# Running cross-attention and quantised-FFN tiles in one straight-line stage with shared PSUM banks

## The edit

The attention loop and the FFN loop become one stage. Each engine's calls are written out one by one, without a loop, in an order that mixes attention calls of later tiles with FFN calls of earlier ones. Semaphore waits become constants, and starting credits go away. The helpers that copied a tile to a fixed place (`x_now` on GpSimd, `tile_bn`, `tile_scale` and `y_s` on VectorE) go away with the loop. Banks are shared: 2 and 3 by scores and gate, 4 and 5 by transposed probabilities, up and the rounding sizes, 6 by values and down, 7 by the two bf16 transposes. Two passes of the token quantisation move to ScalarE. The layer norm ahead of the stage is done in halves, and the output leaves in three parts (tiles 0 to 3, 4 to 6, 7) instead of two.

```diff
 @block.tensor
-            scores_of(0, 0, 0)
-            queries_of(0, 0, range(4))
-            with pe.Fori(0, TILES // 2 - 1) as turn:
...
-            with pe.Fori(0, TILES - 2) as i:
-                gate_and_up(i + 2)
-                down(i)
+            def bank_free(users, mine, n=1):
+                for name in users:
+                    if issued[name]:
+                        pe.wait_ge(s[name], issued[name])
+                issued[mine] += n
+            def scores_of(t):
+                bank_free(("s_taken", "ff_in"), "s_taken")
...
+            def gate_of_tokens(t):
+                pe.wait_ge(s["xT8_done"], t + 1)
+                bank_free(("s_taken", "ff_in"), "ff_in")
+                halves_of_tokens(t, 0)
+            def up_of_tokens(t):
+                bank_free(("pT_done", "ff_read"), "ff_read")
+                if t:
+                    pe.wait_ge(s["t_done"], t)
+                halves_of_tokens(t, 1)
...
+            scores_of(3)
             transpose_tokens(1)
+            queries_of(3, 3)
+            transpose_hidden(0)
+            transpose_probs(2)
+            queries_of(4, 0)
+            gate_of_tokens(1)
+            up_of_tokens(1)
+            values_of(2)
+            scores_of(4)
+            queries_of(4, 1, 2, 3)
+            down(0)
+            scores_of(5)
...
 @block.vector
+            def scale_of_tokens(t):
+                dve.wait_ge(s["rstd_x2"], t + 1)
+                link(nc.vector.tensor_scalar(x[:, t, :], x[:, t, :], mv[:, t, 0:1], tile_rs[:, t % 2:t % 2 + 1], ALU.subtract, ALU.mult))
+                link(nc.vector.tensor_tensor(x_in[:, t % 2, :], x[:, t, :], up_mask[:, :], ALU.mult))
+                link(nc.vector.tensor_reduce(tile_inv[:, t % 2:t % 2 + 1], x_in[:, t % 2, :], axis=AX.X, op=ALU.max, apply_absolute_value=True))
+                link(nc.vector.tensor_scalar(xscale[:, t:t + 1], tile_inv[:, t % 2:t % 2 + 1], 1.0 / FP8_MAX, None, ALU.mult))
+                nc.vector.reciprocal(tile_inv[:, t % 2:t % 2 + 1], xscale[:, t:t + 1]).then_inc(s["x_scaled"], 1)
+            def round_tokens(t):
+                dve.wait_ge(s["x_size_ready"], 2 * t + 2)
+                link(nc.vector.scalar_tensor_tensor(x_in[:, t % 2, :], x_size[:, t % 2, :], LEAST_ADDED, x_in[:, t % 2, :], ALU.max, ALU.add))
+                nc.vector.scalar_tensor_tensor(qx[:, t, :], x_size[:, t % 2, :], LEAST_ADDED, x_in[:, t % 2, :], ALU.max, ALU.subtract).then_inc(s["x_quant"], 1)
...
+            take_scores(3)
+            add_epsilon(3)
+            take_gate(1)
+            take_up(1)
+            scale_scores(3)
+            add_attention(2)
+            scale_of_hidden(1)
+            scale_of_tokens(2)
+            round_hidden(1)
+            take_scores(4)
+            softmax(3)
...
 @block.scalar
+            mean_squares(4, 0)
+            silu_of(1)
+            exponential(3)
+            scale_hidden(1)
+            mean_squares(4, 1)
+            scale_tokens(2)
+            mean_squares(4, 2, 3)
+            take_tokens(2)
+            take_transposed_probs(3, 0)
...
+            exponential(4)
+            silu_of(2)
...
+            exponential(5)
+            silu_of(3)
```

More of the change, by code:

```diff
@@ L313, in _ @@
             o = out.rearrange("b s d -> (b s) d").rearrange("(i p) d -> p i d", p=P)
-            for half in range(2):
-                tiles = slice(half * TILES // 2, (half + 1) * TILES // 2)
-                sp.wait_ge(s["out_done"], (half + 1) * TILES // 2)
+            for tiles in OUT_PARTS:
+                sp.wait_ge(s["out_done"], tiles.stop)
                 sp.dma_start(o[:, tiles, :], x[:, tiles, :]).then_inc(s["stored"], 16)
-            sp.wait_ge(s["stored"], 32)
+            sp.wait_ge(s["stored"], 16 * len(OUT_PARTS))
         @block.gpsimd
@@ L461, in tile_rstd @@
[L461 to L473, removed]
@@ new lines, in product @@
+            def product(t):
+                pool.wait_ge(s["ff_gate"], t + 1)
+                pool.wait_ge(s["ff_read"], t + 1)
+                if t:
+                    pool.wait_ge(s["t_in_ready"], t)
+                pool.tensor_tensor(prod, gate_s[:, t % 2, :], up_s[:, t % 2, :], ALU.mult).then_inc(s["prod_done"], 1)
+            query_rstd(0)
+            query_rstd(1)
+            tile_rstd(0)
+            query_rstd(2)
+            product(0)
+            tile_rstd(1)
+            query_rstd(3)
@@ new lines, in _ @@
+            product(1)
+            tile_rstd(2)
+            query_rstd(4)
+            product(2)
+            tile_rstd(3)
+            query_rstd(5)
+            product(3)
+            tile_rstd(4)
+            query_rstd(6)
+            product(4)
+            tile_rstd(5)
+            query_rstd(7)
+            product(5)
+            tile_rstd(6)
+            tile_rstd(7)
+            product(6)
+            product(7)
+            for turn, tiles in enumerate(OUT_PARTS):
+                rstd("eps5", "rstd_out", turn + 1, tiles)
@@ L687, in mean_squares @@
                     ins.then_inc(s["q_squared"], 1)
[L689 to L709, removed]
@@ L733, in take_hidden, with exponential @@
[L733 to L738, removed]
+            def exponential(t):
+                act.wait_ge(s["s_shifted"], t + 1)
+                nc.scalar.activation(shift[:, t % 2, :, :], shift[:, t % 2, :, :], ACT.Exp).then_inc(s["s_exp"], 1)
@@ new lines, in take_transposed_probs, with scale_tokens @@
+            def take_transposed_probs(t, half):
+                if t >= 2:
+                    act.wait_ge(s["attn_psum"], t - 1)
+                act.wait_ge(s["pT_psum"], 2 * t + half + 1)
+                nc.scalar.activation(pT[:, t % 2, 4 * half:4 * half + 4, :], ps[:, 4 + half, :].rearrange("p (a b) -> p a b", b=P),
+                                     ACT.Identity).then_inc(s["pT_done"], 1)
+            def scale_tokens(t):
+                act.wait_ge(s["x_scaled"], t + 1)
+                nc.scalar.activation(x_in[:, t % 2, :], x_in[:, t % 2, :], ACT.Identity, scale=tile_inv[:, t % 2:t % 2 + 1]).then_inc(s["x_size_ready"], 1)
+                act.wait_ge(s["x_size_ready"], 2 * t + 1)
+                nc.scalar.activation(x_size[:, t % 2, :], x_in[:, t % 2, :], ACT.Abs, scale=ROUND_AT).then_inc(s["x_size_ready"], 1)
@@ new lines, in take_hidden @@
+            def take_hidden(t):
+                act.wait_ge(s["t_psum"], t + 1)
+                if t:
+                    act.wait_ge(s["y2_psum"], t)
+                nc.scalar.activation(t_fp8T, hidden_T.rearrange("p (a b) -> p a b", b=P), ACT.Identity).then_inc(s["tT_done"], 1)
+            mean_squares(0, 0, 1, 2, 3)
+            mean_squares(1, 0, 1)
+            exponential(0)
+            mean_squares(1, 2, 3)
+            take_transposed_probs(0, 0)
+            take_transposed_probs(0, 1)
@@ L739, in _ @@
+            mean_squares(2, 0, 1)
+            exponential(1)
+            scale_tokens(0)
+            mean_squares(2, 2, 3)
+            take_transposed_probs(1, 0)
+            take_transposed_probs(1, 1)
+            take_tokens(0)
+            exponential(2)
+            silu_of(0)
+            mean_squares(3, 0)
+            scale_hidden(0)
+            scale_tokens(1)
+            mean_squares(3, 1, 2)
             take_tokens(1)
-            scale_row(0)
-            gate_of(1, 1)
+            mean_squares(3, 3)
@@ L742, in _ @@
             take_hidden(0)
[L743 to L747, removed]
-            scale_row(TILES - 1)
-            take_hidden(TILES - 1)
+            take_transposed_probs(2, 0)
+            take_transposed_probs(2, 1)
+            mean_squares(4, 0)
+            silu_of(1)
+            exponential(3)
@@ new lines, in _ @@
+            scale_hidden(1)
[4 more added lines that the diff above has]
+            take_transposed_probs(3, 0)
+            take_transposed_probs(3, 1)
+            mean_squares(5, 0)
+            exponential(4)
+            silu_of(2)
+            mean_squares(5, 1, 2)
+            scale_hidden(2)
+            take_hidden(1)
+            scale_tokens(3)
+            mean_squares(5, 3)
+            take_tokens(3)
@@ new lines, in _ @@
+            take_transposed_probs(4, 0)
+            take_transposed_probs(4, 1)
+            take_hidden(2)
+            mean_squares(6, 0)
+            exponential(5)
+            silu_of(3)
+            mean_squares(6, 1, 2)
+            scale_hidden(3)
+            mean_squares(6, 3)
+            scale_tokens(4)
+            take_transposed_probs(5, 0)
+            take_tokens(4)
+            take_transposed_probs(5, 1)
+            exponential(6)
+            silu_of(4)
+            mean_squares(7, 0)
@@ new lines, in _ @@
+            take_hidden(3)
+            mean_squares(7, 1)
+            scale_hidden(4)
+            scale_tokens(5)
+            mean_squares(7, 2, 3)
+            take_tokens(5)
+            take_transposed_probs(6, 0)
+            take_transposed_probs(6, 1)
+            silu_of(5)
+            take_hidden(4)
```

(283 more changed lines are left out.)

331 lines of the change are left out of this document (102 added, 229 removed).

## The program it belongs to

```python
# cross-attention, 16 heads of 128, 64 keys for each of 4 batches
q = rmsnorm((x @ Wq).reshape(B, Sq, H, D), gq)
k = rmsnorm((ctx @ Wk).reshape(B, Skv, H, D), gk)
attn = softmax(einsum("bqhd,bkhd->bhqk", q, k) * scale, axis=-1)
x = layernorm(x + einsum("bhqk,bkhd->bqhd", attn, v).reshape(B, Sq, H * D) @ Wo)
# FFN 256 -> 704 -> 256; qlinear rescales each row to +-448, rounds to fp8
qx, sx, sc = reorder_quantize(x, up_reorder_index)
t = silu(qlinear(qx, sx, sc, w_gate)) * qlinear(qx, sx, sc, w_up)
qt, st, sct = reorder_quantize(t, down_reorder_index)
x = layernorm(x + qlinear(qt, st, sct, w_down))
```

## Baseline

| what | value |
|---|---|
| median of the timed runs | 739.64 us |
| the profiled execution, its own time | 742.04 us |
| span of its profile | 740.3 us |
| TensorE matmul busy, whole span | 601.6 us (81%) |
| VectorE busy, whole span | 480.3 us (65%) |
| ScalarE busy, whole span | 371.2 us (50%) |
| GpSimd busy, whole span | 321.0 us (43%) |
| granted TensorE clock up to 640 us (last fast slice) | 0.9 to 1.0 in nearly every slice |
| granted TensorE clock from 680 us on | 0.50 |

### Its profile

The page is one execution under the profiler, slowest core; times in us unless marked ns, Lnnn a source line. Parts: engine busy times, 40 slices in busy tenths (PEclk is TensorE's granted clock), DMA queues, the critical chain, the costliest instruction groups (busy, mean ns, idle before and its releaser), DMA issues.

```text
span 740.3 us, 11054 instructions
## 1 busy us (share of the span) xinstructions
PE 601.6 (81%) x3587; PEld 463.5 (63%) x3587; DVE 480.3 (65%) x751; ACT 371.2 (50%) x819; POOL 321.0 (43%) x255
## 2 busy tenths in 40 slices
PE   2997348787877789899999999899799999945652
PEld 1457147676866677698888888798346555532321
DVE  2686789999899976724444324324544677786995
ACT  4640849999899954522232213115254455323341
POOL 3802038999799996124222442441123222302221
PEclk9997759999999999999999999999999999975555
DMA  6000523111111206504443324115100000000001
GB/s 243 0 29 0 182 80 137 54 58 58 43 58 48 54 15 214 212 31 149 150 148 146 105 78 141 37 29 197 45 0 1 0 0 0 0 0 1 0 0 57
DMA packets 16937, 51.85 MB, mean 70 GB/s; under 512 B 2673, under 2 KB 8562, under 8 KB 15106
## 3 DMA queue, kind: packets, MB, share of 16 engines
q1 hardware_dynamic: 14066, 41.92, 15.8%
q0 software_dynamic: 2688, 7.34, 3.2%
q10 hardware_dynamic: 144, 2.10, 0.7%
HBM read 46.44 MB, written 4.92 MB: 69 GB/s over the span
## 4 chain that ended last, share of the span: by engine, by line
PE 50%; DVE 18%; ACT 12%; POOL 8%; DMA 6%; issue 5%; SPq 1%; DVEq 0%; POOLq 0%; ACTq 0%
PE ps L1545 10%; PE ps L1605 7%; PE ps L1553 7%; POOL arena L381 5%; ACT arena L558 5%; DVE arena L896 5%; PE ps L1280 4%; ACT arena L569 4%; PE ps L1595 4%; DMA moe_out<-arena,result_now 3%; PE ps L1624 3%; PE ps L1402 2%; PE ps L1568 2%; PE ps L1444 2%; DVE x L1215 2%
## 5 line engine op out<-in xcount | busy, mean ns | idle before, releaser
L381 POOL TENSOR_TENSOR arena<-arena 128x1024 f32<-128x1024 f32 x64 | 151.2, 2374 | 19.3 <-DVE arena L896 14.5
L896 DVE TENSOR_TENSOR_SCAN arena<-arena,ps 128x1024 f32<-128x1024 f32 x64 | 146.0, 2285 | 11.3 <-POOL arena L381 7.9
L1545 PEld LDWEIGHTS ps<-arena 128*128 128x128 f32 x924 | 106.1, 192 | 7.8 <-issue 4.2
L1545 PE MATMUL ps<-arena 128*128 128x128 f32 x924 | 107.4, 276 | 3.4 <-DVE arena L1031 2.7
L1359 PE MATMUL ps<-ident,arena 128*128 128x128 f32 x512 | 68.6, 278 | 30.5 <-ACT arena L569 21.3
L558 ACT ACTIVATE arena<-arena,a_neg 128x510 f32<-128x510 f32 x128 | 84.5, 708 | 4.5 <-DVE arena L896 4.4
L569 ACT ACTIVATE arena<-arena,b_tok 128x512 f32<-128x512 f32 x128 | 84.4, 708 | 3.3 <-DVE arena L887 3.3
L1359 PEld LDWEIGHTS ps<-ident,arena 128*128 128x128 f32 x512 | 55.0, 141 | 43.8 <-ACT arena L569 41.8
L657 ACT ACTIVATE arena<-ps 128x256 f32<-128x256 f32 x63 | 24.1, 383 | 111.4 <-PE ps L1545 111.2
L1377 PE MATMUL ps<-ident,arena 128*128 128x128 f32 x512 | 66.5, 273 | 0.5 <-POOL arena L381 0.5
L1553 PE MATMUL ps<-arena 128*128 128x256 f32 x252 | 59.5, 387 | 0.0
(11 more groups left out here) (281 smaller groups left out, 1044.7 us busy)
## 6 DMA issues: line engine op xcount, KB each, us to landing
arena<-in_w_moe SPq DMA_DIRECT2D x8, 2176.0 KB, 8.8
arena<-c_dram SPq DMA_DIRECT2D x32, 256.0 KB, 3.1
arena<-in_w_o ACTq DMA_DIRECT2D x1, 2048.0 KB, 8.5
arena<-in_w_qT SPq DMA_DIRECT2D x1, 2048.0 KB, 11.0
arena<-moe_out SPq DMA_DIRECT2D x4, 512.0 KB, 5.6
arena<-in_w_q SPq DMA_DIRECT2D x1, 2048.0 KB, 12.1
x<-in_x SPq DMA_DIRECT2D x1, 1024.0 KB, 5.8
arena<-in_w_in SPq DMA_DIRECT2D x1, 1024.0 KB, 7.8
```

What stands on the lines that cost most here:

```text
L381: pool.tensor_tensor(in_chunks(hC[:, unit % 2, :]), in_chunks(h[:, unit % 2, :]), c_bc[:, m % C_BUFS, :].unsqueeze(1).to_broadcast([P, 2, ...
L896: nc.vector.tensor_tensor_scan(h[:, k, :], dA[:, k, :], ps[:, 2 * k:2 * k + 2, :].rearrange("p a b -> p (a b)"), 0.0, ALU.mult, ALU.add).t ...
L1545: ins = nc.tensor.matmul(ps[:, bank, c * P:(c + 1) * P], w13[:, k, chunk * P:(chunk + 1) * P], xT[:, k, :], start=(k == 0), stop=(k == KD ...
```

## A guess before measuring

The prediction took TensorE, nearly balanced with VectorE, to bound the merged stage from about 530 us: 530 + 134 of TensorE work + 5 fill + 12 stalls + 19 drain = 700 us, with 685 to 717 us holding it 8 times in 10.

## On the chip

Change in run time: -4.3%.

The changed kernel takes 708.77 us, the median of 4 runs (705.70 to 709.27), against 739.81 us for the kernel before, measured beside it. The ratio is 0.9569, with a 95% interval of 0.9538 to 0.9599: 31 us less, or 4.3%. The profiled execution took 709.26 us, its span is 707.5 us.

What follows compares the result with a forecast made beforehand.

Steps and rivals of the forecast that it cites:

- Two stages with different limits: Attention stage and FFN stage: TensorE sets the pace at 14.63 us a tile, then VectorE at 6.7 us a tile.
- The two engines nearly balanced: Merged stage, eight tiles: TensorE needs 134 us, VectorE 129 us, so neither hides the other's waits.
- 5 us of fill and 12 us of stalls: Merged stage: 5 us added for fill, 12 us for stalls from fixed orders and shared banks.
- The prediction's route to a slower kernel: Merged stage: shared banks and round trips stall both engines 9 us a tile, about 745 us; chance of slower 0.03.
- 19 us of drain: After the last tile's attention: product, scaling, rounding, down, sum, norm and store take 19 us.
- VectorE beside GpSimd's product: FFN work: a VectorE sum of 0.44 us takes 1.89 us while GpSimd multiplies, already counted in 6.7 us a tile.
- Table loads: ScalarE in the merged stage: alternating Exp and SiLU cost some 9 loads of 1.28 us, on an engine under half busy.

## Afterwards

### Why the prediction was right, and where it was off

The prediction was 700 us, in a range of 685 to 717; measured were 708.8 us, against 739.8 us before. Its direction, its mechanism and most of its size held. Two terms of its sum were off in opposite directions, and the 8.8 us are what was left of them.

**Main cause.** The 31 us come from the order of the calls, which runs FFN tiles behind the attention tiles of a saturated TensorE. With every other part of the change kept and only the calls put back in the order attention first, FFN after, the kernel took 741.2 us, as much as the kernel before (740.9 us in the same series). With the mixed order and the same memory allocation it took 708.1 us. Unrolled calls, constant waits, dropped copies, ScalarE passes, the norm in halves and the three-part store together gave nothing that can be measured in the old order. In the mixed order one of them was tried alone: with the scaling and sizing of the tokens back on VectorE the kernel took 711.9 us against 708.8, a difference that the runs don't settle.

**Two stages with different limits.** The prediction read attention as bound by TensorE (14.63 us a tile) and the FFN as bound by VectorE (6.7 us a tile). That held. In the changed kernel TensorE was busy in 114.2 us of the first 115 us of the merged stage at the full clock, and VectorE's busy time there rose from 69.2 to 87.7 us. In the kernel with the old order VectorE was again busy in 39.9 of 43.0 us of the FFN stage, and a tile again took 7.20 us, though TensorE's clock was 0.70 instead of 0.50. The Trainium skill, "Perfetto Trace Analysis", section "Optimization Strategy", names this case: where the most contended engine changes from regime to regime, interleaving the regimes can help. The rows agree, with 741.2 us apart and 708.1 us mixed.

**The two engines nearly balanced, 134 us of TensorE work against 129 us of VectorE work.** This held roughly: from 530 us to the end TensorE was busy for 146.0 us, part of it at a lower clock, and VectorE for 133.0 us. Relieving one of them alone brought little, as a near balance would have it. Taking 1.0 us a tile off VectorE (a maximum over 8 keys instead of 64) left the time at 708.75 us, with TensorE still full. Taking 1.7 us a tile off TensorE (half the sum of two query groups left out) moved its last query matmul by 3.9 us of 13.8 us and the median by 1.9 us, and waits for ScalarE and VectorE opened. That 1.9 us is within the spread of the runs (704.9 to 709.9 us); the span, 704.7 against 707.5 us, points the same way. VectorE was busy in only 87.7 of the first 115 us, so the limit that came next is probably made of round trips between the engines as well; no run separates the two.

**5 us of fill and 12 us of stalls.** This term was too large. Attention ended at 674.9 us where the sum had 681. From 530 us to there TensorE was idle for 8.6 us instead of 17, and only 0.9 us of that fell before 652 us. Its busy time was 136.4 us, near the 134 of the sum, although the matmuls of the last FFN tiles were still to come; part of it ran at a lower clock. The prediction's route to a slower kernel was 9 us of stalls a tile from shared banks and long round trips, and that did not come. With the rounding sizes moved out of the shared banks the kernel took 708.1 us, and the span shortened by 1.5 us.

**19 us of drain: the mis-sized term.** It counted one FFN tile after the last tile's attention (product, scaling, rounding, down, sum, norm and store). Measured are 32.6 us, from 674.9 us to the end of the span at 707.5 us. Two whole tiles stood there, and the sum of tile 5 as well: VectorE first reads tile 6's gate result (676.3 us), then tile 7 is quantised, tile 6 is rounded, and only at 687.3 us is tile 7's up result read. So FFN work in the written order lags attention by about two tiles. That each tile's long path through scores, softmax, values and rounding makes this lag necessary is likely but not shown, since no run had another mixed order. The drain was 13.6 us longer and the end of attention 6.1 us earlier than in the sum, which makes the miss of 7.5 us in the span. The other 1.3 us are the difference between span and timed median.

**VectorE beside GpSimd's product.** The prediction said that this cost was already in its 6.7 us a tile. On average that was fair, but in the drain two slowed passes stand in the chain of waits: a 128x256 multiply of 0.43 us took 1.78 us at 678.4 us, and a 128x4 addition of 0.17 us took 1.50 us at 688.6 us. GpSimd's products ran beside them, 1.7 us each:

```profile
678.22 1.71 POOL L462 TENSOR_TENSOR arena<-arena 128x704 f32<-128x704 f32 x1 [1.32 <-ACT arena L718]
688.38 1.67 POOL L462 TENSOR_TENSOR arena<-arena 128x704 f32<-128x704 f32 x1 [8.46 <-DVE arena L1207]
```

Together the two slowed passes are 2.7 us longer than usual; what the drain would be without them no run shows. The Trainium skill, "SBUF — State Buffer", section "SBUF: two separate sides", describes one pair of ports that GpSimd shares with VectorE passes that have two inputs in SBUF or run in a two-port mode; whoever starts first holds it for its whole instruction. The times agree: the slow passes start 0.2 us after the products and end 0.3 us and 0.02 us behind them. The multiply has two inputs in SBUF; in which mode the addition, with one input, ran is not in the trace.

**Table loads.** About nine were predicted, at 1.28 us each. The trace has ten of them before Exp and SiLU, against four in the kernel before. Some stand in the chain of waits, as at 571.4 and 643.2 us, where TensorE had other matmuls to do; no run removed them, so what they cost is open.

### What to carry to other kernels

When two neighbouring stages fill different engines, add up each engine's work over both stages: the larger sum is what a mixed order can approach. Here 134 us of TensorE's work was estimated, attention ended 144.9 us after the start of the stage, and the order alone brought the gain. Then size the drain by itself: count how many tiles of the second stage are still unfinished when the first ends (two here, 32.6 us), since no other tiles are left to fill the waits between the engines there. Relieving one of two nearly level engines brought little here: 8.0 us less of VectorE's work brought nothing, and 13.8 us less of TensorE's work at most a few us. So test with a run before rewriting a pass.

### What the runs showed of the hardware

- The granted clock of TensorE falls toward the end although the engine still has work in every stretch: 0.59 in 665 to 675 us, with 7.9 of 10 us busy, and 0.50 from 685 us on. After 4.50 us of idling ahead of 667.07 us, the same 8 transposes took 1.94 us against 1.07 us at 653 us, and the 16 values instructions 5.50 us against 3.67 us. With 9 unused matmuls added in the gap before them the clock stayed at 1.00 and they took 1.04 and 3.69 us. The Trainium skill, "TensorE: Matmul & The Clock Gate", section "What's actually happening", says that the throttled state is the default and that activity releases it. This pair of traces agrees.
- A VectorE pass of 4 elements per partition took 1.50 us beside a GpSimd product, nine times the 0.17 us of the same pass over 3 elements. So a short pass can be held up for nearly the whole product.
- The changed kernel's runs spread over 705.7 to 709.3 us, with a mean granted clock between 0.942 and 0.948; the fastest run had the highest, but the other three do not line up with their clocks (708.3 us at 0.946, 709.3 us at 0.942 and at 0.947).
